# Value products of the four heads of a key tile in one block, and maximum score 3 behind it

## The chip, the core and the metric

The kernel runs on one core of a Trainium2 chip. The metric is device time of one execution in microseconds (us); lower is better. An execution of the kernel before took 3063.1 us (median of 3 runs, 3062.47 to 3063.57).

## What is computed

Four transformer layers on x of 4 batches × 512 tokens × 256 features. Each has an attention on a context of the same shape and a mixture of experts behind it. The change touches the attention of layers 0, 1 (with rotary positions) and 2 (with a key mask), which have 16 heads of 16 features. For each batch and head:

```
scores = q @ k^T / sqrt(16)            # 512 x 512, layer 2: + mask
p = softmax(scores)
out = p @ v                            # 512 x 16
x = x + concat(heads) @ Wo^T + bo
```

Layer 3's attention and all four expert stages are other code, which the change does not touch.

## The kernel before, in words

One program runs the stages one after the other. The stage of the change is `heads_attend_phase`. It has 16 groups: for each batch b (4, the first three in a hardware loop, the last written out) and each g in 0 to 3, four heads side by side. A group runs over four key tiles kt of 128 keys.

Three kinds of matmul stand in TensorE's queue:

- Maximum scores (L714, into SA): queries on the partitions, 128 queries × 512 keys of one head, bf16 in parts. They serve only to find each query's maximum. VectorE reduces them (L803, in layer 2 L799 with the mask) into M. There are 16 a group, four heads j by four query tiles qt, and SA has two banks, which alternate: a score waits until the reduction two before it is done (`sa_free`).
- Turned scores (L732, into ST; in layer 2 each is followed by a mask matmul, L735): keys on the partitions, 128 keys × 512 queries, with the negative maxima in as extra rows. Heads come in pairs. ScalarE turns a pair into probabilities with one exponential (L843, 128 × 1024).
- Value products (L746, into O): for head j the 128 × 32 values of the key tile are the weights, the 128 × 512 fp32 probabilities stream. The result of head j has partitions 32j to 32j + 31 of O. Each product shows as two matmul instructions.

The order in TensorE's queue is written out by hand in `group`. The maximum scores are those of the group two ahead, the turned scores those of the next key tile. A key tile kt with its four maximum scores (qt 0 to 3 of head kt) runs: maximum score 0, turned scores of pair 0, maximum score 1, turned scores of pair 1, maximum score 2, value product of head 0, maximum score 3, value products of heads 1 to 3. In the texts here these maximum scores are called score 0 to score 3. In the last two groups (15 and 16) there is no group two ahead and no maximum score.

When a group's 16 maxima are there, VectorE splits them into three bf16 parts (L812 to L819, `split`). After key tile 0 TensorE transposes them for the next group (L721), ScalarE copies them (L848), and a DMA on SyncE's queue puts them into rows of Qs (L655). The first turned scores of that group wait for it. After a group's last key tile ScalarE copies O out (L852, `o_copied`), and GpSimd copies the next batch's values into Vg (L881); both wait on `pv_done`, which counts the key tiles whose value products are done. The exponentials of kt + 1 wait on it too, since `probs` has two slots. SyncE also loads Qs and Ks of the next batch when a group's turned scores are done (L636), and in layer 0 clears a scratch tensor (L666).

The waits of the value products:

```
if kt == 0 and j == 0:
    pe.wait_ge(o_copied, b * NG + g + 1)
    pe.wait_ge(v_copied[g], b + 1)
if j % 2 == 0:
    pe.wait_ge(exp_done, b * (8 * NG) + 8 * g + 2 * kt + j // 2 + 3)
```

and of the turned scores:

```
pe.wait_ge(exp_done, b * (8 * NG) + 8 * g + 2 * kt + pair + 1)
```

Of the kernel before, what the change touches and what calls it, by code (L numbers as in the profile page):

```python
# [28 lines left out]
GH = 4  # L29
NG = H // GH  # L30
# [561 lines left out]
def heads_attend_phase(nc, k, o, layer, masked):  # L592
# [8 lines left out]
    with ExitStack() as ctx:  # L601
# [20 lines left out]
        v_copied = [ph.sem(f"v_copied{g}") for g in range(NG)]  # L622
# [4 lines left out]
        st_ready, exp_done, pv_done, o_copied = (ph.sem(n) for n in ("st_ready", "exp_done", "pv_done", "o_copied"))  # L627
# [12 lines left out]
        def later(b, g, d):  # L640

            return b + (g + d) // NG, (g + d) % NG

        with nc.Block() as block:
# [62 lines left out]
            @block.tensor  # L707
            def _(pe):
                def maxima_scores(b, g, j, qt):

                    if j == 0 and qt == 0:
                        pe.wait_ge(qk_loaded[g], b * LOADS + LOADS)
                    pe.wait_ge(sa_free, b * (NG * UA) + g * UA + j * TPB + qt + 1)
                    mm = nc.tensor.matmul(SA[:, qt % 2, :], Qs[0:SR, g, j, qt * P:(qt + 1) * P], Ks[0:SR, g, j, :],  # L714
                                          start=True, stop=True)
                    mm.then_inc(sa_ready, 1)

                def turn_maxima(b, g):
                    pe.wait_ge(split, b * (NG * SPLIT) + SPLIT * (g + 1))
                    pe.wait_ge(m_copied, b * NG + g + 1)  # L720
                    nc.tensor.transpose(MT[:, 0:P], mparts[:, g % 2, :], k.identb[:]  # L721
                                        ).then_inc(m_turned, 1)

                def turned_scores(b, g, kt, pair):

                    if kt == 0 and pair == 0:
                        pe.wait_ge(m_loaded[g], 16 * b + 16)

                    pe.wait_ge(exp_done, b * (8 * NG) + 8 * g + 2 * kt + pair + 1)
                    for i in range(2):  # L730
                        j = 2 * pair + i
                        mm = nc.tensor.matmul(ST[:, pair, i, :], Ks[0:SR + MR, g, j, kt * P:(kt + 1) * P],  # L732
                                              Qs[0:SR + MR, g, j, :], start=True, stop=not masked)
                        if masked:
                            mm = nc.tensor.matmul(ST[:, pair, i, :], k.identb[:], k.penT[:, b * TPB + kt, :],  # L735
                                                  start=False, stop=True)
                    mm.then_inc(st_ready, 1)

                def weigh_values(b, g, kt, heads):
                    for j in heads:  # L740
                        if kt == 0 and j == 0:
                            pe.wait_ge(o_copied, b * NG + g + 1)
                            pe.wait_ge(v_copied[g], b + 1)
                        if j % 2 == 0:
                            pe.wait_ge(exp_done, b * (8 * NG) + 8 * g + 2 * kt + j // 2 + 3)
                        mm = nc.tensor.matmul(O[j * HS:(j + 1) * HS, :], Vg[:, g, kt, j, :], probs[:, kt % 2, j, :],  # L746
                                              start=(kt == 0), stop=(kt == TPB - 1))
                    if heads[-1] == GH - 1:
                        mm.then_inc(pv_done, 1)

                def group(b, g, last):
                    for kt in range(TPB):

                        ahead = None if last and g >= NG - 2 else later(b, g, 2)
                        for i in range(2):
                            if ahead:
                                maxima_scores(*ahead, kt, i)
                            if kt < TPB - 1:
                                turned_scores(b, g, kt + 1, i)
                            elif not (last and g == NG - 1):  # L760
                                turned_scores(*later(b, g, 1), 0, i)
                        if ahead:
                            maxima_scores(*ahead, kt, 2)
                        weigh_values(b, g, kt, (0,))
                        if ahead:
                            maxima_scores(*ahead, kt, 3)
                        weigh_values(b, g, kt, (1, 2, 3))
                        if kt == 0 and not (last and g == NG - 1):
                            turn_maxima(*later(b, g, 1))

                pe.sem_inc(pv_done, 2)
                for j in range(GH):
                    for qt in range(TPB):
                        maxima_scores(0, 0, j, qt)
                for j in range(GH):
                    for qt in range(TPB):
                        maxima_scores(0, 1, j, qt)
                    if j == 0:
                        turn_maxima(0, 0)
                pe.wait_ge(set_up, 3)  # L780
                for pair in range(2):
                    turned_scores(0, 0, 0, pair)
                with pe.Fori(0, B - 1) as b:
                    for g in range(NG):
                        group(b, g, False)
                for g in range(NG):
                    group(B - 1, g, True)
# [1534 lines left out]
```

## Time and profile before

| | |
|---|---|
| median of 3 runs | 3063.1 us (3062.47 to 3063.57) |
| profiled execution, span of its trace | 3059.3 us |
| TensorE matmul busy | 2430.0 us (79%) |
| VectorE busy | 1906.8 us (62%) |
| ScalarE busy | 1234.3 us (40%) |
| GpSimd busy | 808.6 us (26%) |
| value products L746 | 383.4 us busy, 1536 instructions |
| maximum scores L714 | 317.7 us, 768 |
| turned scores L732 | 253.0 us, 768 |
| reductions L803, masked L799 | 339.3 us, 512 and 173.8 us, 256 |
| mean granted clock of TensorE | 0.882 |

The span runs from the first to the last instruction of the one profiled execution; for that execution the profile gives no other time. The engine names in the rows are PE for TensorE's matmuls, PEld for its weight loads, DVE for VectorE, ACT for ScalarE, POOL for GpSimd. A granted clock of 1.00 is 2.4 GHz, 0.50 is 1.2 GHz. Matmuls are pipelined, so a matmul's shown duration (0.38 us) is longer than the distance to the next one's start (0.22 us): distances of starts are what the queue takes. A timeline row may merge several instructions (x3); its length then runs from the first's start to the last's end. A bracket gives the engine's idle time before the row and what ended it. Three stretches hold the attention stages: about 98 to 366 us, 812 to 1079 us, 1908 to 2236 us.

### The profile page before, as it was taken

To read this page: it belongs to the slowest core of one execution; us is meant where nothing else is said; L and a number is where in the kernel's file an instruction comes from. 1 tells how busy PE (TensorE), PEld (TensorE's weight loads), DVE (VectorE), ACT (ScalarE), POOL (GpSimd) and SP (SyncE) were. 2 spreads that over 40 slices of the span, in tenths; PEclk is the share of its full clock that TensorE was granted. 3 is DMA by queue.
4 is the path that set the end of the run, shared out by engine and by line. 5 is a ranking of instruction groups with operands and counts; after the bars stand their busy time and mean duration, and the time that the engine had idled before them with its cause. 6 is when DMAs were issued, how large, how long until landed. Compare 5 with 4: busy or idle time off the path is not lost. (4 is left out here: it accounts for less than half of the span.)

```text
span 3059.3 us, 42365 instructions
## 1 busy us (share of the span) xinstructions
PE 2430.0 (79%) x13577; PEld 1627.8 (53%) x13598; DVE 1906.8 (62%) x4081; ACT 1234.3 (40%) x1797; POOL 808.6 (26%) x549
## 2 busy tenths in 40 slices
PE   6699856994699963999999985899961983917993
PEld 5122146993322242888888864222241882817993
DVE  6577555886677645767676775666543665734663
ACT  4255524652255542444444434344441531313530
POOL 3100034334200031434343433000034226051114
PEclk8699977997699976999999998799985996958996
DMA  3433106642422102222222224222101622124313
GB/s 119 103 71 74 33 14 221 229 144 80 111 53 47 28 7 67 88 89 88 88 88 87 90 93 122 73 56 56 23 5 53 206 87 69 44 74 146 134 47 93
DMA packets 185736, 260.12 MB, mean 85 GB/s; under 512 B 24608, under 2 KB 140217, under 8 KB 185504
## 3 DMA queue, kind: packets, MB, share of 16 engines
q1 hardware_dynamic: 172544, 235.09, 25.6%
q0 software_dynamic: 7680, 18.52, 2.0%
q10 hardware_dynamic: 5376, 4.72, 0.9%
q8 instruction: 83, 1.36, 0.2%
q14 instruction: 53, 0.43, 0.0%
HBM read 206.20 MB, written 48.76 MB: 83 GB/s over the span
## 5 line engine op out<-in xcount | busy, mean ns | idle before, releaser
L843 ACT ACTIVATE att_probs<-att_ST 128x1024 f32<-128x1024 f32 x384 | 378.0, 1022 | 334.8 <-PE att_ST L732 196.7
L803 DVE TENSOR_REDUCE att_M<-att_SA 128x1 f32<-128x512 f32 x512 | 339.3, 689 | 147.6 <-PE att_SA L714 144.2
L746 PE MATMUL att_O<-att_probs,att_Vg 128*32 128x512 f32 x1536 | 383.4, 608 | 0.0
L714 PE MATMUL att_SA<-att_Ks,att_Qs 96*128 96x512 bf16 x768 | 317.7, 415 | 76.3 <-DMA att_Ks<-kparts 51.5
L76 POOL TENSOR_TENSOR experts_W_low<-experts_raw,experts_W_high 128x768 fp32r<-128x768 f32 x136 | 250.9, 1846 | 417.2 <-ACT experts_W_high L2090 417.2
L76 DVE TENSOR_TENSOR experts_hid_low<-experts_full,experts_hid_high 128x512 fp32r<-128x512 f32 x136 | 244.7, 1799 | 105.4 <-ACT experts_hid_high L2095 105.4
L714 PEld LDWEIGHTS att_SA<-att_Ks,att_Qs 96*128 96x128 bf16 x768 | 74.6, 98 | 425.0 <-DVE att_M L803 224.3
L732 PE MATMUL att_ST<-att_Qs,att_Ks 99*128 99x512 bf16 x768 | 253.0, 386 | 3.6 <-DMA att_Qs<-att_mT 1.7
L799 DVE CUSTOM_DVE_ANT_0 att_masked_scores<-att_SA,att_pen 128x512 f32<-128x512 f32 x256 | 173.8, 686 | 121.1 <-issue 119.8
L76 POOL TENSOR_TENSOR matrices_W_low<-matrices_raw,matrices_W_high 128x2048 fp32r<-128x2048 f32 x29 | 133.9, 4617 | 364.0 <-ACT matrices_W_high L1748 364.0
L81 PE MATMUL experts_Y<-matrices_W_high,experts_hT_high 128*128 128x256 f32 x768 | 226.9, 295 | 1.8 <-DVE experts_hT_low L76 1.8
L82 PE MATMUL experts_Y<-matrices_W_low,experts_hT_high 128*128 128x256 f32 x768 | 215.6, 281 | 0.0
L83 PE MATMUL experts_Y<-matrices_W_high,experts_hT_low 128*128 128x256 f32 x768 | 215.5, 281 | 0.0
L1804 DVE CAST experts_hT_high<-experts_h 128x320 fp32r<-128x320 f32 (+1 forms) x320 | 175.1, 554 | 50.7 <-ACT experts_h L1758 49.6
L881 POOL COPY att_Vg<-heads_V 128x256 f32 (+1 forms) x48 | 19.1, 407 | 682.4 <-PE att_O L746 682.2
L81 PE MATMUL experts_Hb<-experts_xgT_high,matrices_W_high 128*128 128x320 f32 (+1 forms) x640 | 193.7, 303 | 3.3 <-DVE experts_xgT_low L76 3.0
L83 PE MATMUL experts_Hb<-experts_xgT_high,matrices_W_low 128*128 128x320 f32 (+1 forms) x640 | 192.5, 301 | 0.0
L82 PE MATMUL experts_Hb<-experts_xgT_low,matrices_W_high 128*128 128x320 f32 (+1 forms) x640 | 192.5, 301 | 0.0
L81 PE MATMUL experts_Y<-experts_W_high,experts_hid_high 128*128 128x256 f32 x544 | 178.5, 328 | 0.0
L2104 ACT ACTIVATE experts_sil<-experts_G 128x512 f32<-128x512 f32 x136 | 81.4, 598 | 224.0 <-PE experts_CB L2060 224.0
L1705 PE MATMUL experts_T<-kept_identf,experts_xg 128*128 128x128 f32 x192 | 38.6, 289 | 163.3 <-DMA experts_xg<-xg 161.8
L2090 ACT CAST experts_W_high<-experts_raw 128x768 fp32r<-128x768 f32 x136 | 113.8, 838 | 101.6 <-PE experts_Y L83 101.6
(378 smaller groups left out, 6060.6 us busy)
## 6 DMA issues: line engine op xcount, KB each, us to landing
experts_raw<-in_w_gated SPq DMA_DIRECT2D x136, 384.0 KB, 2.9
matrices_raw<-in_L_ffn_w SPq DMA_DIRECT2D x32, 1024.0 KB, 6.5
matrices_raw<-in_L_ffn_W SPq DMA_DIRECT2D x16, 1024.0 KB, 7.1
kparts<-proj_parts SPq DMA_DIRECT2D x36, 256.0 KB
qparts<-proj_parts SPq DMA_DIRECT2D x36, 256.0 KB
att_Qs<-qparts SPq DMA_DIRECT2D x48, 192.0 KB, 3.0
att_Ks<-kparts SPq DMA_DIRECT2D x72, 128.0 KB, 3.1
matrices_raw<-in_L_ffn_c_fc SPq DMA_DIRECT2D x8, 1024.0 KB, 6.7
```

Of the source, the lines that this page charges most:

```text
L76: return vector.tensor_tensor(pair.low, full, pair.high.bitcast(F32), ALU.subtract)
L81: nc.tensor.matmul(out, lhsT.high, rhs.high, start=start, stop=False, skip_group_check=True)
L82: nc.tensor.matmul(out, lhsT.high, rhs.low, start=False, stop=False, skip_group_check=True)
L83: return nc.tensor.matmul(out, lhsT.low, rhs.high, start=False, stop=stop, skip_group_check=True)
L714: mm = nc.tensor.matmul(SA[:, qt % 2, :], Qs[0:SR, g, j, qt * P:(qt + 1) * P], Ks[0:SR, g, j, :], start=True, stop=True)
L732: mm = nc.tensor.matmul(ST[:, pair, i, :], Ks[0:SR + MR, g, j, kt * P:(kt + 1) * P], Qs[0:SR + MR, g, j, :], start=True, stop=not masked)
L746: mm = nc.tensor.matmul(O[j * HS:(j + 1) * HS, :], Vg[:, g, kt, j, :], probs[:, kt % 2, j, :], start=(kt == 0), stop=(kt == TPB - 1))
L799: ins = nc.vector.tensor_tensor_reduce(masked_scores[:, qt % 2, :], SA[:, qt % 2, :], pen[:, g // 2, qt, :], 1.0, 2 * NEG, ALU.add, ALU.ma ...
L803: ins = nc.vector.tensor_reduce(M[:, g % 2, c:c + 1], SA[:, qt % 2, :], AX.X, ALU.max)
L843: nc.scalar.activation(probs[:, kt % 2, 2 * pair:2 * pair + 2, :], ST[:, pair], ACT.Exp).then_inc(exp_done, 1)
L1804: nc.vector.tensor_copy(part(n).high, h[:, j % HR, :]).then_inc(h_high, 1)
L2090: nc.scalar.copy(W.high[:, e % NW], raw[:, e % NW]).then_inc(w_high, 1)
```

## The change

`weigh_values` no longer takes a list of heads. It waits once, for both exponentials of the key tile (the count for head 2, `+ 4`), and issues all four heads' products. `group` calls it once a key tile, behind maximum score 2, and maximum score 3 follows. Instructions, operands and counts of the semaphores are otherwise the same.

```
--- before.py
+++ after.py
@@ -736,17 +736,15 @@
                                                   start=False, stop=True)
                     mm.then_inc(st_ready, 1)
 
-                def weigh_values(b, g, kt, heads):
-                    for j in heads:
-                        if kt == 0 and j == 0:
-                            pe.wait_ge(o_copied, b * NG + g + 1)
-                            pe.wait_ge(v_copied[g], b + 1)
-                        if j % 2 == 0:
-                            pe.wait_ge(exp_done, b * (8 * NG) + 8 * g + 2 * kt + j // 2 + 3)
+                def weigh_values(b, g, kt):
+                    if kt == 0:
+                        pe.wait_ge(o_copied, b * NG + g + 1)
+                        pe.wait_ge(v_copied[g], b + 1)
+                    pe.wait_ge(exp_done, b * (8 * NG) + 8 * g + 2 * kt + 4)
+                    for j in range(GH):
                         mm = nc.tensor.matmul(O[j * HS:(j + 1) * HS, :], Vg[:, g, kt, j, :], probs[:, kt % 2, j, :],
                                               start=(kt == 0), stop=(kt == TPB - 1))
-                    if heads[-1] == GH - 1:
-                        mm.then_inc(pv_done, 1)
+                    mm.then_inc(pv_done, 1)
 
                 def group(b, g, last):
                     for kt in range(TPB):
@@ -761,10 +759,9 @@
                                 turned_scores(*later(b, g, 1), 0, i)
                         if ahead:
                             maxima_scores(*ahead, kt, 2)
-                        weigh_values(b, g, kt, (0,))
+                        weigh_values(b, g, kt)
                         if ahead:
                             maxima_scores(*ahead, kt, 3)
-                        weigh_values(b, g, kt, (1, 2, 3))
                         if kt == 0 and not (last and g == NG - 1):
                             turn_maxima(*later(b, g, 1))
```

## Rows read from the trace of the kernel before

**Rows 1.** Stretches: length, busy us of each engine, granted clock, DMA share, GB/s

```profile
112.00:129.00 17.00, 15.99 (x34) 3.07 (x32) 12.36 (x22) 4.24 (x5) 0.00 (x0) 0.50 0.20 57
141.38:348.26 206.88, 205.51 (x846) 51.86 (x845) 148.20 (x261) 110.13 (x130) 4.96 (x12) 1.00 0.28 65
348.26:365.50 17.24, 16.07 (x93) 3.26 (x91) 0.45 (x3) 14.52 (x17) 0.00 (x0) 1.00 0.08 21
...
1965.00:2214.86 249.86, 248.90 (x1037) 72.42 (x1053) 155.04 (x677) 115.50 (x131) 4.86 (x12) 1.00 0.19 47
```

**Rows 2.** Timeline of a key tile, layer 0: start, us, engine, line, operation

```profile
324.61 0.39 PE L714 MATMUL att_SA<-att_Ks,att_Qs 96*128 96x512 bf16 x1
...
324.84 0.60 PE L732 MATMUL att_ST<-att_Qs,att_Ks 99*128 99x512 bf16 x2
325.04 1.99 DVE L803 TENSOR_REDUCE att_M<-att_SA 128x1 f32<-128x512 f32 x3 [0.62 <-PE att_SA L714]
...
325.27 0.38 PE L714 MATMUL att_SA<-att_Ks,att_Qs 96*128 96x512 bf16 x1
...
325.47 1.94 ACT L843 ACTIVATE att_probs<-att_ST 128x1024 f32<-128x1024 f32 x2 [1.84 <-PE att_ST L732]
...
325.92 0.38 PE L714 MATMUL att_SA<-att_Ks,att_Qs 96*128 96x512 bf16 x1
...
326.23 1.05 PE L746 MATMUL att_O<-att_probs,att_Vg 128*32 128x512 f32 x2
...
327.21 0.39 PE L714 MATMUL att_SA<-att_Ks,att_Qs 96*128 96x512 bf16 x1
...
327.53 1.06 PE L746 MATMUL att_O<-att_probs,att_Vg 128*32 128x512 f32 x6
...
328.52 0.39 PE L714 MATMUL att_SA<-att_Ks,att_Qs 96*128 96x512 bf16 x1
```

**Rows 3.** Timeline of a group without maximum scores, layer 2, TensorE

```profile
2216.58 1.07 PE L746 MATMUL att_O<-att_probs,att_Vg 128*32 128x512 f32 x8
2217.58 0.23 PE L721 MATMUL att_MT<-kept_identb,att_mparts 128*128 128x128 bf16 x1
```

**Rows 4.** Timeline at two ends of groups, layer 0

```profile
141.87 1.27 DVE L803 TENSOR_REDUCE att_M<-att_SA 128x1 f32<-128x512 f32 x2
...
204.27 0.69 DVE L803 TENSOR_REDUCE att_M<-att_SA 128x1 f32<-128x512 f32 x1 [0.61 <-PE att_SA L714]
...
205.15 0.39 PE L714 MATMUL att_SA<-att_Ks,att_Qs 96*128 96x512 bf16 x1
...
205.79 1.87 DVE L803 TENSOR_REDUCE att_M<-att_SA 128x1 f32<-128x512 f32 x3
...
206.53 0.39 PE L714 MATMUL att_SA<-att_Ks,att_Qs 96*128 96x512 bf16 x1
```

**Rows 5.** Timeline of a key tile, layer 2, TensorE (masked)

```profile
2205.15 0.39 PE L714 MATMUL att_SA<-att_Ks,att_Qs 96*128 96x512 bf16 x1
...
2207.34 0.38 PE L714 MATMUL att_SA<-att_Ks,att_Qs 96*128 96x512 bf16 x1
2207.65 1.05 PE L746 MATMUL att_O<-att_probs,att_Vg 128*32 128x512 f32 x2
2208.63 0.39 PE L714 MATMUL att_SA<-att_Ks,att_Qs 96*128 96x512 bf16 x1
```

**Rows 6.** Timeline of the maxima's way, short group of layer 1

```profile
1065.93 0.25 ACT L848 COPY att_mT<-att_MT 48x128 bf16<-48x128 bf16 x1
...
1068.49 0.82 PE L732 MATMUL att_ST<-att_Qs,att_Ks 99*128 99x512 bf16 x3 [0.79 <-DMA att_Qs<-att_mT]
```

**Rows 7.** Timeline of the first value block of layer 0, TensorE

```profile
124.86 0.63 PE L714 MATMUL att_SA<-att_Ks,att_Qs 96*128 96x512 bf16 x1
125.42 1.92 PE L746 MATMUL att_O<-att_probs,att_Vg 128*32 128x512 f32 x2
127.27 0.61 PE L714 MATMUL att_SA<-att_Ks,att_Qs 96*128 96x512 bf16 x1
```

## The prediction

> **What bounds the kernel now.** I read the views in the order of the row groups. The stretch table comes first [rows 1]. The change touches only the three attention stages of layers 0, 1 and 2, and within them the 14 groups of four heads that still have maximum scores of a later group to issue. The stretch from the first group's output copy to the fourteenth's holds 13 of these: 206.88 us in layer 0, 15.9 us a group (layer 1 has the same order without a mask, and I take it as alike), and 249.86 us in layer 2, 19.2 us a group. In both stretches TensorE is busy 99% of the time at a granted clock of 1.00 (2.4 GHz), while VectorE has 148 of 207 us and ScalarE 110. So TensorE's queue sets the pace, and the question is what is next behind it.
>
> The timeline of one key tile shows what fills the queue [rows 2]. The kernel issues maximum score 0 (324.61), two turned scores, maximum score 1 (325.27), two turned scores, maximum score 2 (325.92), head 0's value product (326.23), maximum score 3 (327.21), the products of heads 1 to 3 (327.53), and then the next key tile (328.52): 3.91 us. A score matmul takes 0.22 us of the queue (three in 0.66). Head 0's product alone, two instructions as all fp32 ones here, takes 0.98 us (326.23 to 327.21); the three others together, six instructions, take 0.99 us (327.53 to 328.52). Three heads cost what one costs, because their 32 output columns lie side by side. Each step from a score to a value product takes 0.31 or 0.32 us where score to score takes 0.22. VectorE, in turn, had waited 0.62 us for a maximum score before 325.04: it starves while the value products run.
>
> **What the change removes.** It removes one of the two value blocks of a key tile. Score 3 no longer comes 1.31 us ahead of the next score 0 (327.21 to 328.52), but 0.22 us. The four-head block is in the trace of before already: groups 15 and 16 of each attention have no maximum scores, so there all eight instructions stand together, 2216.58 to 2217.58, 1.00 us [rows 3]. I take 0.98 to 1.00, no more than for one head. The saving in TensorE's queue is 1.31 − 0.22 = 1.09 us a key tile. 168 key tiles change (3 attentions × 14 groups × 4); the other 24 have no maximum scores, and keep their order. If only the queue counted it would be 183 us. It is less, since VectorE's round trip comes up next.
>
> **The walk of a key tile, layers 0 and 1.** Prices: a score's start to its reduction's start 0.43 (324.61 to 325.04); two reductions back to back 0.60 apart (two in 1.27, less the last one's own 0.67 to 0.69); the reduction's start to the start of the score that takes its bank 0.74 (205.79 to 206.53) [rows 2, 4]. Count from score 3 at 0. Its reduction starts at 0.43. The next score 0 starts at 0.22, reduction at 1.03. Turned scores hold the queue from 0.44 to 0.88. Score 1 needs the bank of score 3: 0.43 + 0.74 = 1.17; reduction at 1.63. Turned scores to 1.83. Score 2 needs the bank of score 0, free at 1.77, so it starts at 1.83. The block starts at 2.14, score 3 at 3.13. So 3.13 us instead of 3.91: 0.78 of the 1.09 us is kept, 0.3 goes to the wait for score 3's bank.
>
> At a group's end VectorE splits the maxima between the last reduction and the next: 1.52 us from reduction to reduction (204.27 to 205.79) [rows 4]. Before, this lay mostly beside a value block: score 2 came 1.38 us after score 0 (205.15 to 206.53) where it is 1.31 elsewhere, 0.07 us for the tile. Now score 0's reduction starts at 0.43 + 1.52 = 1.95, score 2 at 1.95 + 0.74 = 2.69, the block at 3.00, score 3 at 3.99. So of the four tiles three take 3.13 and one 3.99: 13.38 us. The same walk for before is 3 × 3.91 + 3.98 = 15.71; the real 15.9 holds another 0.2 us (the transpose of the maxima, loop edges), which I leave in both. Saving 2.33 us a group, × 28 groups = 65 us.
>
> **Layer 2** has four more matmuls a key tile for the mask. Before: 1.31 from score 3 to score 0, 2.19 from score 0 to score 2 (2205.15 to 2207.34), 0.31, 0.98, in all 4.79 [rows 2, 5]. After: 0.22 + 2.19 + 0.31 + 0.99 = 3.71. Score 1 comes at 0.22 + 1.09 = 1.31, past its bank's 1.17, so all of the 1.08 is kept. At the group's end score 2 comes at 2.69 instead of 2.41: 0.28 lost. 4 × 1.08 − 0.28 = 4.04 us a group, × 14 = 57 us.
>
> **Parts at nothing.** The two waits on exponentials become one for the later pair. The turned scores of the next key tile, just ahead in the queue, already wait for the same count, so it is met. Only in the last key tile of each attention is it real; there heads 0 and 1 start up to one exponential later, but heads 2 and 3 ended that block before too. ScalarE needs 110 of 207 us, and even the short last groups, 17.24 us for eight key tiles (2.2 each) [rows 1], run faster than 3.13, so it doesn't bind. The output copy and the copy of values (GpSimd's queue, on the same count of finished blocks) move with the block's end. The maxima's way back to the turned scores is ScalarE copy, SyncE's issue, DMA: 2.56 us from copy to first user (1065.93 to 1068.49) [rows 6]. In the walk turned scores start at 0.44 and the first exponential 0.63 later (324.84 to 325.47); the second pair's scores start at 1.39, so its exponential runs from 2.02 to about 3.0, the copy follows there, and the next group's turned scores are due at 2 × 3.13 + 0.44 = 6.7: some 3.6 us for 2.56, a slack of 1 us. Stack loads are issued more than a group ahead on SyncE's queue; 13 us cover them.
>
> **Sum.** 65 + 57 = 122 us. The profiled execution shows its span, 3059.3 us; the median of the runs is 3063.1, 3.8 more, and I carry that over: 3059.3 − 122 + 3.8 = **2941 us**. Bounds: the whole queue saving of 183 us would need VectorE's round trip to cost nothing (2880), which the bank's round trip excludes [rows 2, 4]; if the split alone were hidden, 28 × 0.86 + 14 × 0.28 = 28 us more are won (2913). On the other side the four-head block is the term that carries all; its upper end is priced in the first rival.
>
> **Rivals.** (1) **The block of four is dearer in this place.** If the fourth head ran by itself behind the three, the block would be today's two put together, 0.98 + 0.99 = 1.97 us [rows 2]. That is the upper end: 168 × 0.98 = 165 us over my sum, 3106, slower than before, as VectorE's work beside the first block is lost too. The break-even is 122 / 168 = 0.73 us a block. A third of the way, +0.33 us, gives 168 × 0.33 = 55 us, 2996, and that is the time I give this rival. Against it: six instructions in 0.99 and eight in 1.00 us [rows 2, 3]. The Trainium skill's page "TensorE: Matmul & The Clock Gate", section "Part 3: Packing small matmuls — row/col tiling", measures a speedup of 2.38 for three column tiles and 3.07 for four row tiles, not 3 and 4. By that rule an estimate for the block is 4 / 3.07 = 1.3 times one product's time, and the whole would come to some 2990 us; the trace doesn't agree for three heads, which cost 0.99 us to one head's 0.98.
> (2) **Maxima arrive late.** If other copies hold the queue and the way takes twice as long, 5.1 us for the 3.6 there are, the turned scores of each group wait 1.5 us: × 42 groups = 63 us, 3004. For: the short groups do wait for this DMA [rows 6]; against: those run at 2.2 us a key tile.
> (3) **Slower: the clock.** TensorE now gets idle in layers 0 and 1, 0.3 us a key tile and 1.2 at a group's end, and falls to 1.2 GHz. It started at that level (0.50) in the score-only stretch before the first value block, where a product took 1.85 us (125.42 to 127.27) and a score-to-block step 0.56 (124.86 to 125.42) [rows 1, 7]. A key tile would be seven scores at twice 0.22, 0.56 and 1.85: 5.5 us (3.93 now), +1.57 × 112 = 176; with layer 2's 57 won, 3182. For: the short groups, which have 16.07 of 17.24 us busy (93%), stay at 1.00 [rows 1], and the walk leaves less, about 85%, 11.4 of 13.4 us. Against: the idle pieces are 0.3 and 1.2 us long, and the score-only stretch filled far less of the queue, two scores to two reductions. It decides if one such piece is enough to lower the clock.
> (4) **No change**, 3063: VectorE already sets the pace. Its 72% of the stretch and its waits for scores speak against it [rows 1, 2].
>
> **How the numbers follow.** The walk as it stands: 0.74. The split hidden too, 2913: 0.08. Dearer block: 0.08. Late maxima: 0.05. Clock: 0.03. No change: 0.02. A measurement of this kernel can tell 0.2%, 6 us, from no change. Faster 0.95, same 0.02, slower 0.03. The range takes in the first three cases, 2912 to 2996; a tenth is left out.
>
> **What would show it.** Right: eight value instructions in one group everywhere; the 13-group stretches at about 177 us (13 × 13.6) and 197 us (13 × 15.2); the next score 0 right behind score 3; TensorE waiting for a reduction ahead of score 1, and some 0.9 us longer once a group; clock at 1.00. Wrong: blocks of over 1.1 us, a clock of 0.50 in these stretches, waits for the maxima's DMA, or layers 0 and 1 saving as much as layer 2.

## The result, and the profile after

The kernel after takes 2935.6 us (median of 4 runs, 2931.3 to 2937.6) where the one before takes 3062.8 in the same comparison: ratio 0.9586, 95% interval 0.9572 to 0.9599, 127 us less. The profiled executions differ by 123.6 us (spans 3059.3 and 2935.7). The forecast was 2941 us. Of the 5.4 us between, 1.6 are saving beyond the sum; the other 3.8 are the distance from span to median, which I had carried over and which was absent this time: the profiled execution was the slowest of its four (span 2935.7, median 2935.6).

The stretch table of after, from the output copy of the first group to that of the fourteenth in layers 0, 1 and 2 (columns as in [rows 1]):

```profile
136.36:311.16 174.80, 159.33 (x846) 43.85 (x845) 140.14 (x260) 110.87 (x130) 4.83 (x12) 1.00 0.35 79
...
812.50:987.60 175.10, 159.38 (x846) 43.87 (x845) 140.17 (x260) 110.87 (x131) 4.83 (x12) 1.00 0.25 53
1891.50:2091.20 199.70, 195.23 (x1037) 65.64 (x1053) 148.72 (x676) 115.58 (x130) 4.83 (x12) 1.00 0.25 59
```

The 13 groups of layer 0 took 206.88 us and take 174.80; layer 2 went from 249.86 to 199.70 [rows 1]. With layer 1 (206.80 to 175.10) that is 114 of the 124 us. TensorE is no longer busy all the time in layers 0 and 1 (159.33 of 174.80, 91%), but still is in layer 2 (98%), and its clock is at 1.00 (2.4 GHz) in all three.

The timeline of a key tile of layer 0 and of the group end behind it:

```profile
254.31 0.61 PE L714 MATMUL att_SA<-att_Ks,att_Qs 96*128 96x512 bf16 x2
...
254.74 2.52 DVE L800 TENSOR_REDUCE att_M<-att_SA 128x1 f32<-128x512 f32 x4 [0.62 <-PE att_SA L714]
254.75 0.60 PE L732 MATMUL att_ST<-att_Qs,att_Ks 99*128 99x512 bf16 x2
...
255.49 0.39 PE L714 MATMUL att_SA<-att_Ks,att_Qs 96*128 96x512 bf16 x1
...
255.71 0.60 PE L732 MATMUL att_ST<-att_Qs,att_Ks 99*128 99x512 bf16 x2
...
256.15 0.38 PE L714 MATMUL att_SA<-att_Ks,att_Qs 96*128 96x512 bf16 x1
...
256.46 1.06 PE L745 MATMUL att_O<-att_probs,att_Vg 128*32 128x512 f32 x8
...
257.46 0.60 PE L714 MATMUL att_SA<-att_Ks,att_Qs 96*128 96x512 bf16 x2
...
257.88 0.69 DVE L800 TENSOR_REDUCE att_M<-att_SA 128x1 f32<-128x512 f32 x1 [0.62 <-PE att_SA L714]
...
258.61 0.17 DVE L809 TENSOR_SCALAR att_mparts<-att_M 128x16 bf16<-128x16 f32 x1
...
259.36 1.89 DVE L800 TENSOR_REDUCE att_M<-att_SA 128x1 f32<-128x512 f32 x3
260.11 0.10 PEld L714 LDWEIGHTS att_SA<-att_Ks,att_Qs 96*128 96x128 bf16 x1 [1.15 <-DVE att_M L800]
260.11 0.39 PE L714 MATMUL att_SA<-att_Ks,att_Qs 96*128 96x512 bf16 x1 [0.66 <-DVE att_M L800]
260.43 0.16 PEld L745 LDWEIGHTS att_O<-att_probs,att_Vg 128*32 128x32 f32 x8 [0.23 <-issue]
```

Score 3 and the next score 0 now stand together (254.31, x2), and the next pair comes 3.15 us later (257.46), against 3.91 us in [rows 2]. All eight value instructions are one block of 1.00 us (256.46 to 257.46). Two turned scores at 254.75 hold the queue for 0.44 us, to 255.19, but score 1 starts at 255.49: 0.30 us of waiting for the bank that score 3's reduction frees. At the group's end VectorE reduces score 3 at 257.88, splits from 258.61, and comes to the next reduction at 259.36. Score 2, which needs the bank of that reduction, starts at 260.11, and "0.66 <- DVE att_M" is TensorE's wait for it. In [rows 4] the same score 2 came 1.38 us after score 0; here it comes 2.43 us after (257.68 to 260.11).

The turned scores of layer 0's next group find their maxima there in time. ScalarE's copy of them started at 264.47, 3.04 us behind the score 3 at 261.43, where the walk had about 3.0, and the next group's first turned scores start at 268.16, 3.69 us later, for the 2.56 of [rows 6].

A key tile of layer 2, TensorE alone:

```profile
2068.43 0.60 PE L714 MATMUL att_SA<-att_Ks,att_Qs 96*128 96x512 bf16 x2
...
2069.74 0.38 PE L714 MATMUL att_SA<-att_Ks,att_Qs 96*128 96x512 bf16 x1
...
2070.84 0.38 PE L714 MATMUL att_SA<-att_Ks,att_Qs 96*128 96x512 bf16 x1
2071.14 1.07 PE L745 MATMUL att_O<-att_probs,att_Vg 128*32 128x512 f32 x8
2072.14 0.60 PE L714 MATMUL att_SA<-att_Ks,att_Qs 96*128 96x512 bf16 x2
```

3.71 us from score 3 to score 3, where [rows 5] and 1.31 us more gave 4.79. Score 1 is 1.09 us after score 0's start at 2068.65: no wait.

### The profile page after: what moved, and what is told of

It reads as the page before. It is cut to its first block and busy times, and to the rows that moved or that the text cites. A ratio compares the mean times of both kernels' runs of the same rounds, so it can differ in the third digit from the quotient of the medians.

```text
span 2935.7 us, 42356 instructions
## 1 busy us (share of the span) xinstructions
PE 2269.4 (77%) x13577; PEld 1601.6 (55%) x13598; DVE 1885.1 (64%) x4081; ACT 1236.7 (42%) x1797; POOL 809.2 (28%) x549
## 5 line engine op out<-in xcount | busy, mean ns | idle before, releaser
L800 DVE TENSOR_REDUCE att_M<-att_SA 128x1 f32<-128x512 f32 x512 | 325.4, 686 | 93.4 <-PE att_SA L714 89.2
L714 PE MATMUL att_SA<-att_Ks,att_Qs 96*128 96x512 bf16 x768 | 292.8, 414 | 109.4 <-DMA att_Ks<-kparts 51.7
L714 PEld LDWEIGHTS att_SA<-att_Ks,att_Qs 96*128 96x128 bf16 x768 | 65.1, 98 | 415.9 <-DVE att_M L800 252.7
L745 PE MATMUL att_O<-att_probs,att_Vg 128*32 128x512 f32 x1536 | 205.3, 607 | 1.4 <-ACT att_probs L840 1.4
```

What stands on the lines that cost most here:

```text
L800: ins = nc.vector.tensor_reduce(M[:, g % 2, c:c + 1], SA[:, qt % 2, :], AX.X, ALU.max)
```

## The experiments

Each was measured against the kernel before on its own chip; a time in us compares with 2935.6 (after) or 3061 to 3063 (before). A "group" is a thirteenth of the stretch between the first and the fourteenth output copy.

**The merged wait alone, in the old order.**

```
 if kt == 0 and j == 0: ...
-if j % 2 == 0:
-    pe.wait_ge(exp_done, ... + 2 * kt + j // 2 + 3)
+if j == 0:
+    pe.wait_ge(exp_done, ... + 2 * kt + 4)
```

> The order of before (head 0, score 3, heads 1 to 3) with the one merged wait of after, ahead of head 0. My theory says the whole gain comes from one value block less a key tile, and the merged wait is met already by the turned scores ahead of it: 3063 us, ratio to before 1.000 within 0.002. Rival, that the separate waits cost time in TensorE's queue (each of the two could add up to the 0.1 us that a block's start takes over a score's): 168 x 0.1 = 17 us less, 3046.

3060.9 us, ratio 0.9994 (0.9982 to 1.0007). The wait costs and saves nothing; the order is the change.

**Two heads and two heads around score 3.**

```
-weigh_values(b, g, kt, (0,))
+weigh_values(b, g, kt, (0, 1))
 ...
-weigh_values(b, g, kt, (1, 2, 3))
+weigh_values(b, g, kt, (2, 3))
```

> Heads 0 and 1, score 3, heads 2 and 3. Theory: a block costs 0.98 to 1.00 us whatever number of heads is in it, and two blocks stay two blocks, so 3063 us, ratio 1.000 within 0.003. Rival, that it is head 0 alone that is dear (a block with one head is not filled, more heads side by side in the first block save time): some part of the 127 us shows, below 3050. Rival, blocks get dearer with each head: two heads and two heads differ from one and three by the sums, over 3070 or below 3055.

3062.0 us, ratio 0.9996 (0.9983 to 1.0008). TensorE's timeline of this run shows two blocks of four instructions:

```profile
242.54 1.05 PE L746 MATMUL att_O<-att_probs,att_Vg 128*32 128x512 f32 x4
243.53 0.39 PE L714 MATMUL att_SA<-att_Ks,att_Qs 96*128 96x512 bf16 x1
243.85 1.05 PE L746 MATMUL att_O<-att_probs,att_Vg 128*32 128x512 f32 x4
244.83 0.39 PE L714 MATMUL att_SA<-att_Ks,att_Qs 96*128 96x512 bf16 x1
```

0.99 and 0.98 us. With one, two, three or four heads a block takes 0.98 to 1.00 us in these traces; what counts here is the number of blocks.

**After, with reductions over half the keys in layers 0 and 1.** The search for the maximum sees keys 0 to 255 only.

```
-nc.vector.tensor_reduce(M[...], SA[:, qt % 2, :], AX.X, ALU.max)
+nc.vector.tensor_reduce(M[...], SA[:, qt % 2, 0:S // 2], AX.X, ALU.max)
```

> After, with VectorE's unmasked reductions over the first 256 of the 512 keys only: the kernel leaves out half of the keys in the search for the maximum in layers 0 and 1. Theory: the key tile of layers 0 and 1 (3.14 us) holds 0.25 to 0.3 us in which TensorE waits for the bank that the reduction of score 3 frees. With a reduction 0.27 us shorter this wait nearly ends: tile 2.87, group end 3.46, group 12.3 instead of 13.4 us, so 28 x 1.1 = 31 us less than after, about 2905; layer 2 unchanged (15.3 us a group). Rival, TensorE's queue alone sets the pace since the block is one: under 5 us less, 2932. Rival, VectorE's throughput sets it: 4 x 0.27 a tile, 112 x 1.08 = 121 us less, 2815.

2894.3 us, ratio 0.9458 (0.9437 to 0.9480), 41 us less than after. The stretches:

```profile
130.30:289.00 158.70, 152.15 (x846) 43.84 (x845) 91.91 (x260) 110.07 (x131) 4.80 (x12) 1.00 0.37 86
...
1847.40:2047.10 199.70, 196.21 (x1054) 65.63 (x1053) 148.69 (x676) 115.54 (x131) 4.80 (x12) 1.00 0.24 59
```

A group of layer 0 takes 12.2 us instead of 13.45, and layer 2, whose reductions are unchanged, stays at 199.70 us. 28 × 1.25 = 35 us; the 32 scores ahead of the first group in each of the two layers give 2 × 4.4 more (19.9 us instead of 24.3), which I had not counted here: 44 us, where the two profiled executions differ by 45 (spans 2935.7 and 2890.8). VectorE's busy time fell by 48 us a stretch and the stretch by 16: neither its throughput nor TensorE's queue alone is the bound, but the round trip over two banks from score to reduction to the next score.

**Before, with the same half reductions.**

> Before, with VectorE's unmasked reductions over the first 256 of the 512 keys only: the kernel leaves out half of the keys in the search for the maximum in layers 0 and 1, as in the half reductions on after, which won 41 us there. Theory: in before TensorE's queue set the pace in layers 0 and 1, no wait for a bank was in it but 0.1 to 0.2 us at a group's end, so 28 x 0.15 = 4 us and some us in the score-only start of the two stages (32 scores each, 0.1 us each, 6 us): 3052, at most 12 us less than before. Rival, the bank's round trip bounded before as much as it bounds after: 41 us less, 3022.

3048.1 us, ratio 0.9955 (0.9938 to 0.9973), 13 us less.

```profile
136.20:340.30 204.10, 204.10 (x846) 51.84 (x845) 97.28 (x260) 110.18 (x131) 4.83 (x12) 1.00 0.29 66
```

The 13 groups went from 206.88 to 204.10 us, with TensorE busy for all of it. The scores ahead of the first group again give 2 × 4.3 us, and the groups 14 × 0.2 in each layer, 5.6 together, which is what group ends and loop edges had cost: 14 us for the 13 measured. I had given 12 at most: the scores ahead of the first groups gave 8.6 us and not 6. The same edit wins 16 us in this stretch of after and 2.8 in that of before: the bound moved from the queue to the bank's round trip.

**After, with score 3 ahead of the block.**

```
 maxima_scores(*ahead, kt, 2)
+maxima_scores(*ahead, kt, 3)
 weigh_values(b, g, kt)
-maxima_scores(*ahead, kt, 3)
```

> After, with score 3 ahead of the value block instead of behind it. Same work, one block. Theory: VectorE then has two reductions to do beside the block, and at a group's end the split lies beside the block instead of ahead of score 2. By the walk a usual tile of layers 0 and 1 stays near 3.1 us, and the group end falls from 3.97 to about 3.4: group 12.8 instead of 13.4 us in layers 0 and 1, 14.9 to 15.0 instead of 15.3 in layer 2, together 28 x 0.55 + 14 x 0.3 = 20 us less than after: about 2916. Rival, the split's place does not matter and the group end costs what it costs: 2935 within 4. Rival, score 3 waits for its bank ahead of the block and delays all: each tile about 0.2 us more, 2960.

2924.9 us, ratio 0.9549 (0.9532 to 0.9566), 11 us less than after. Groups of 13.05 us in layers 0 and 1 (169.7 / 13) and 15.1 in layer 2 (196.8 / 13): half of the gain that was expected. TensorE's timeline at a group's end of layer 0:

```profile
186.08 1.06 PE L745 MATMUL att_O<-att_probs,att_Vg 128*32 128x512 f32 x8
...
189.60 1.06 PE L745 MATMUL att_O<-att_probs,att_Vg 128*32 128x512 f32 x8
...
191.97 0.90 PE L714 MATMUL att_SA<-att_Ks,att_Qs 96*128 96x512 bf16 x2
192.81 1.07 PE L745 MATMUL att_O<-att_probs,att_Vg 128*32 128x512 f32 x8
...
195.95 1.07 PE L745 MATMUL att_O<-att_probs,att_Vg 128*32 128x512 f32 x8
```

From block to block the usual tile has 3.14 us (192.81 to 195.95) as in after: its 0.3 us of waiting stands ahead of score 3 now (scores 2 and 3 take 0.90 us at 191.97, where a pair without a wait takes 0.60). The group's end has 3.52 us (186.08 to 189.60), 0.4 more; I had 0.3, and none for the tile behind it, which has 3.21. The run also tells the two parts of the change apart: with score 3 on the other side of the block the gain is kept, so it comes from the one block and not from score 3's place behind it.

**After, with the split behind the third reduction of the next group, then behind the second.** Here is the second, shortened; the first has `qt == 3`. The last group's split stands behind the loop.

```
 for qt in range(TPB):
+    if before and j == 0 and qt == 2:
+        split_maxima(*before)
 ...
-    split_maxima(b, g)        # at the end of group
+group(*later(b, g, 2), later(b, g, 1))   # the split is that of the group before
```

> After, with VectorE's split of a group's maxima moved behind the third reduction of the next group, where VectorE waits 0.6 us for score 3 behind the value block. Theory: the 0.83 us of the group end (3.97 us for a tile that is 3.14 elsewhere) lies in that wait, some 0.2 us stay: 28 x 0.6 + 14 x 0.25 = 20 us less than after, about 2915. Rival, the split is only moved: TensorE's transpose of the maxima now waits for it, or score 3's reduction is late by the same 0.8 us: 2935.

2918.1 us, ratio 0.9540 (0.9521 to 0.9559), 17 us less than after. Layers 0 and 1 have groups of 12.8 us, as expected, but layer 2 won nothing (199.8 us the stretch). Its timeline says why:

```profile
2043.04 1.07 PE L745 MATMUL att_O<-att_probs,att_Vg 128*32 128x512 f32 x8
...
2044.04 0.39 PE L714 MATMUL att_SA<-att_Ks,att_Qs 96*128 96x512 bf16 x1
...
2044.39 0.17 DVE L818 TENSOR_TENSOR att_mparts<-att_rest,att_mparts 128x16 bf16<-128x16 f32 x1
...
2044.62 0.23 PE L721 MATMUL att_MT<-kept_identb,att_mparts 128*128 128x128 bf16 x1 [0.20 <-DVE att_mparts L818]
```

The transpose, in TensorE's queue right behind score 3 (2044.04), waits for the last part of the split (2044.39) and starts 0.58 us after score 3 instead of 0.22. The rival of the expectation held in this layer. The same wait stands in layers 0 and 1, where the transpose at 149.13 waited 0.25 us for the split and came 0.64 us after score 3 (148.49).

> The order of after with the split behind the second reduction of the next group, one reduction earlier than in the split-later run (2918 us), where layer 2 won nothing (15.4 us a group) and its trace shows TensorE's transpose of the maxima waiting for the split. Theory: the split is then over when the transpose comes, so layer 2 wins what the walk gave it, 15.0 instead of 15.4 us a group, 14 x 0.4 = 5 us; layers 0 and 1 stay within 0.1 us of 12.8 a group; 2913. Rival, layer 2's group end costs the same wherever the split is: 2918 and 15.3 to 15.4 us a group.

2908.7 us, ratio 0.9499 (0.9482 to 0.9515), 27 us less than after.

```profile
136.50:300.20 163.70, 157.18 (x846) 43.89 (x845) 138.06 (x260) 110.80 (x130) 4.83 (x12) 1.00 0.36 83
...
1870.60:2064.70 194.10, 193.12 (x1037) 65.71 (x1053) 148.09 (x676) 115.58 (x130) 4.84 (x12) 1.00 0.25 60
```

Layer 2 has 14.9 us a group instead of 15.4, as expected. Layers 0 and 1 have 12.6, where I had them stay within 0.1 of 12.8; they too had lost a wait of the transpose, which fits a time 4 us under the 2913 expected. The split now lies behind the reduction of score 1 and ends while the value block runs.

**Score 3 ahead of the block, turned scores one by one; then the late split (`qt == 2`) on top.** The loop is shortened; `turned_scores` takes the head or heads to do, and `turn` leaves it out at the very end.

```
+for qt, turned in enumerate((((0, 0),), ((0, 1), (1, 0)), ((1, 1),), ())):
+    if ahead:
+        maxima_scores(*ahead, kt, qt)
+    for pair, head in turned:
+        if turn:
+            turned_scores(*after, pair, (head,))
+weigh_values(b, g, kt)
```

> Score 3 ahead of the block (as in the run before, 2925) and the turned scores one by one: score 0, one turned score, score 1, two turned scores, score 2, one turned score, score 3, block. VectorE gets its scores at more even distances. By the walk a group of layers 0 and 1 falls by 0.2 us, 12.8 instead of 13.0, layer 2 the same: 28 x 0.2 = 6 us less than 2925, about 2919. Rival, single turned scores delay the exponentials and the block waits for them: over 2930.

2913.8 us, ratio 0.9524 (0.9504 to 0.9543); groups of 12.8 and 14.95 us. I had expected 12.8 and no change in layer 2 (15.1), 2919 us; it took 5 us less, of which layer 2 is 14 × 0.18 = 2.6.

> The order of the spread run, and the split of the maxima behind the second reduction of the next group. If both effects were apart they would add (20 + 16 us less than after); by the walk they are mostly the same effect, the split beside a block: 12.6 to 12.8 us a group in layers 0 and 1, 14.9 in layer 2, about 2914 to 2919, no more than 5 us off the spread run. Rival, they add: 2900.

2904.2 us, ratio 0.9486 (0.9470 to 0.9503): 31 us less than after and 157 less than before. By the median it is the fastest kernel here that leaves nothing out, though its interval overlaps that of the split behind the second reduction (0.9482 to 0.9515); its groups in layers 0 and 1 take 12.4 us where that run's take 12.6. The two effects overlap, but not as fully as I expected: 10 us on top of the spread run, not 5 at most.

```profile
134.60:296.40 161.80, 161.47 (x846) 40.38 (x845) 136.88 (x262) 110.15 (x131) 4.80 (x12) 1.00 0.38 85
...
1862.80:2056.80 194.00, 193.03 (x1037) 65.73 (x1053) 147.99 (x678) 115.44 (x131) 4.80 (x12) 1.00 0.25 60
```

## Why the forecast came out

**The four-head block** was the term that carried all. It measured 1.00 us in layers 0 and 2, as the rows of the groups without maximum scores had shown [rows 3]. The run with two and two heads confirms that the number of heads in a block costs nothing that matters. The first rival, a dearer block, is out. Of the Trainium skill's page "TensorE: Matmul & The Clock Gate", section "Part 3: Packing small matmuls — row/col tiling", the speedups of 2.38 and 3.07 do not hold for this block: three heads took 0.99 us and four 1.00, against 0.98 for one, which is 3.0 and 3.9 times as fast as one by one. The same section's formula, one product and about 4 ns for each further tile, gives 0.98 + 0.012 = 0.99 us as an estimate, and with that the trace agrees (1.00).

**The key tile of layers 0 and 1**: forecast 3.13 us, measured 3.15, with the 0.3 us wait for score 3's bank where the walk had it. Half reductions show it from both sides: 16 us a stretch when the bank is what one waits for, 2.8 when the queue is.

**The group end**: forecast 3.99 us, measured 3.97 (257.46 to 261.43, the next score 3). Moving the split alone won 17 and 27 us, so it is the split and not something else at that place. The bound that I had given for a hidden split was 28 us, at 2913; the second placement won 27 and reached 2909.

**Layers 0 and 1 together** won 28 × (15.91 − 13.45) = 69 us, against 65. Here the mis-sized term is the 0.2 us a group that I had left on both sides for the transpose and the loop edges. After, three tiles of 3.15 and one of 3.97 are 13.42 of 13.45: the transpose now lies in the wait for the bank. So the 13 groups took 174.8 us where I had named 177.

**Layer 2** won 14 × (19.22 − 15.36) = 54 us, against 57. The key tile came out at 3.71 us as forecast. The term mis-sized is the group end: I gave it 0.28 us; 15.36 − 4 × 3.71 = 0.52 us are there, 0.06 of it the transpose and the rest the split and the loop edge, which the 0.28 left no room for (every fourth group takes 15.8 us, the others 15.3). Before, TensorE's queue had covered them. So these 13 groups took 199.7 us where I had named 197. A group's end in layer 2, VectorE and TensorE:

```profile
1968.67 0.69 DVE L796 CUSTOM_DVE_ANT_0 att_masked_scores<-att_SA,att_pen 128x512 f32<-128x512 f32 x1 [0.62 <-issue]
...
1970.32 0.69 DVE L796 CUSTOM_DVE_ANT_0 att_masked_scores<-att_SA,att_pen 128x512 f32<-128x512 f32 x1
...
1971.08 0.39 PE L714 MATMUL att_SA<-att_Ks,att_Qs 96*128 96x512 bf16 x1 [0.27 <-DVE att_M L796]
```

The walk had priced the split by layer 0's rows: 1.52 us from reduction to reduction. With the masked reduction it is 1.65 (1968.67 to 1970.32), and score 2 came 2.84 us behind score 3 (1968.24), not 2.69.

The two errors, +4 and −3 us, cancel by luck, and the sum of 122 us stands against 123.6 between the profiled executions. Outside of the 13-group stretches more happens than I had, but it cancels too. The first group of layer 0 fell from 19.20 to 14.30 us, those of the others by 5.1 and 3.8, together 14 us where 2.3, 2.3 and 4.0 were due. And the experts' stage between layers 1 and 2, which no edit touches, took 833.30 us instead of 829.60. Both stretches in the stretch table of the kernel before:

```profile
122.20:141.40 19.20, 19.20 (x67) 4.29 (x66) 11.28 (x19) 9.41 (x11) 0.00 (x0) 0.82 0.17 50
1078.70:1908.30 829.60, 703.10 (x4008) 587.48 (x4008) 557.29 (x745) 346.29 (x536) 314.54 (x182) 0.93 0.26 83
```

The same two in after:

```profile
122.10:136.40 14.30, 13.95 (x67) 3.61 (x66) 9.63 (x15) 9.29 (x12) 0.00 (x0) 0.85 0.16 46
1005.00:1838.30 833.30, 705.82 (x4008) 588.68 (x4008) 559.27 (x745) 346.61 (x536) 315.80 (x182) 0.92 0.28 83
```

And in the run with the merged wait alone, which has the old order:

```profile
121.90:138.70 16.80, 16.80 (x67) 4.13 (x66) 11.18 (x19) 9.21 (x11) 0.00 (x0) 0.95 0.30 69
1076.00:1909.10 833.10, 707.08 (x4009) 589.51 (x4009) 559.43 (x745) 346.63 (x536) 314.06 (x182) 0.92 0.27 83
```

That run has the first group at 16.80 us and the experts' stage at 833.10, and the run with two and two heads, old order too, has 17.10 and 837.30. So the 3.7 us of the stage are not the change's: the profile of before is the one that stands apart. In the first group the same order took 19.20 us at a mean granted clock of 0.82, 17.10 at 0.93 and 16.80 at 0.95: up to 2.4 us go with the moment at which the clock rises. How much of after's fall to 14.30, at 0.85, is due to that moment and how much to the change, these profiles don't tell.

**The clock** was the slower rival. TensorE's busy share fell to 91% (I had reckoned 85%, from the queue; the view counts a matmul's own 0.38 us, not the 0.22 to the next, and so shows short waits smaller than they are), with waits of 0.3 us each key tile, and the granted clock stayed at 1.00. **Late maxima**: the turned scores wait 1.7 us for that copy before and after alike, over the whole span, all of it in two short groups (318.47 and 994.73), so its slack was enough elsewhere. **The merged wait** was nothing, as its own run shows. One number of the rivals was off by its own rows: the tile of before is 3.91 us and not the 3.93 in the clock's price, 2 us of its 176.

## What to carry to other kernels

Count the blocks, not only the matmuls. Here the four narrow products, side by side in the columns, took one product's time (1.00 us) as long as nothing stood between them, and one foreign matmul in the middle cost 1.09 us of queue. When the engine that sets the pace is relieved, walk the next round trip (here score, reduction, free bank) with start-to-start distances before booking the whole gain: the 183 us taken off the queue here came to 127 in the time. And a short serial job of another engine (the split, 0.8 us) that was free beside the old bound has to be put beside the long block again; that was worth 27 of 31 further us.

## What the runs showed of the hardware

A value block of eight fp32 instructions takes 1.00 us and one of two 0.98. Going from a score to a block costs about 0.1 us more than from score to score (0.31 against 0.22). Whether going back costs anything lies within the block's 1.00 us and isn't told apart here.

The cost of VectorE's loop turn depends on what stands there. With the split at the group's end every fourth group of layer 0 took 13.8 us and the others 13.4. In a fourth group the next reduction starts 0.51 us after the split's last part has started (232.07 to 232.58); in another group it is 0.12 us (259.24 to 259.36).

```profile
232.07 0.18 DVE L816 TENSOR_TENSOR att_mparts<-att_rest,att_mparts 128x16 bf16<-128x16 f32 x1
232.58 0.69 DVE L800 TENSOR_REDUCE att_M<-att_SA 128x1 f32<-128x512 f32 x1 [0.33 <-issue]
...
259.24 0.18 DVE L816 TENSOR_TENSOR att_mparts<-att_rest,att_mparts 128x16 bf16<-128x16 f32 x1
259.36 1.89 DVE L800 TENSOR_REDUCE att_M<-att_SA 128x1 f32<-128x512 f32 x3
```

With the split behind the second reduction, all took 12.6 and the fourth did not stand out, though the loop is the same.
